# Output product of a tile issued after the turn of the probabilities, in a stream of local attention layers

## The chip, the cores and the metric

The kernel runs on one core of one Trainium2 chip. The metric is the device time of one launch in microseconds, as the median of several runs. A profile of one further execution is read beside it. Its clock counts from the first instruction, and its span is the time from the first instruction to the last.

## What is computed

The program is a block of several layers over 4 sequences of 1024 rows of 128 numbers: a feed-forward part, a distance attention, a feed-forward part, a pair of local attention layers, a causal attention, and the pair of local layers again. The change touches only the local layers, which run twice with the same weights. Each of the two layers of a pair computes this, in float32:

```
h = shift_token(x)                       # half of the columns from the row before
q, k, v = split(h @ wqkv, 3)             # 8 heads of 64
q = l2norm(q) * qs;  k = l2norm(k) * ksc
q, k = rotary_xpos(q, k)
sim  = (8 * q) . k                       # window of 64 rows, and the 64 rows ahead of it
attn = softmax(where(mask, -max, sim))
o = attn . v
x = x + o @ wo                           # the output product
h = layernorm(shift_token(x))
a, g = split(h @ w1 + b1, 2)
x = x + (a * gelu(g)) @ w2 + b2
```

## The kernel before

`local_layers` streams 64 tiles of 128 rows (32 tiles of each of two layers) through all five engines. Four tiles form a group. The program of each engine is a list of ticks, one for each tile, four ticks (r = 0 to 3) for each step. In the tick of a tile t every engine also works on older tiles: the scores of tile t-2, the turn of the probabilities and the weighted values of tile t-3, the output product of tile t-4, and once per step the feed-forward part of a group that is two or three groups old. The order within a tick is written by hand, one list per engine (the functions `ticks`), and semaphores hold the engines together. Steps run from 0 to 18 in each call: steps 0 to 2, 6 to 10 and 15 to 18 are unrolled, steps 3 to 5 and 11 to 14 stand in two hardware loops. The two calls of `local_layers` lie at about 770 to 1552 us and 2930 to 3706 us of the span.

The names that the prediction speaks of, with the lines of the profile:

- TensorE, in the order of a tick: `qk` (L929, queries and keys of the newest tile), `tq` (L945, turn of the rotated queries and keys), `values` (L938), `scores` (L955 puts the mask in, L961 adds the products), `project` (L999, the output product: four matmuls into columns 0 to 127 of `bank_ty`), `pt` (L973, the turn of the probabilities: eight transposes into `bank_pt`), `weighted` (L988, the weighted values into `bank_vo`). Besides, r = 3 has `up(ffn, 2)` (L1021) after `tq` and `t1` (L918, turn of the next group's rows) ahead of `weighted`; r = 2 has `t3` (L1010, turn of the normalised rows) ahead of `weighted` and `up(ffn, 0)`, `up(ffn, 1)` (L1021) behind it; r = 0 has `down` (L1029) ahead of `weighted`.
- VectorE in a tick: at r = 3 `hidden(ffn, 0)` and `hidden(ffn, 1)` (L1235), then `totals` (L1207, L1209), `normalised` (L1174, in the first six steps of a call only), `rotate` (L1189 to L1194, the last one writes `norm2`), at r = 3 `hidden(ffn, 2)` (L1235), then `residual` (L1214, adds the output product to H), `tops` (L1200 and L1202, row maxima of the scores, and scores minus maxima), at r = 0 `out` (L1242) and `row_moments`, at r = 1 `centred` (L1230).
- ScalarE in a tick: at r = 3 the first two `gates` (L1130), `attention_out` (L1121, writes attnT), `squares` (L1094, writes sq), `heads` (L1103, L1104, writes qT and kT), `values` (L1098), `turned_out` (L1117, copies `bank_pt` to probT), at r = 3 `columns` (L1088, writes hT), at r = 2 `t3` (L1125), `exp` (L1113), and at r = 2 a load of the Gelu table (L1161).
- GpSimd in a tick: `scale` (L852, probabilities times the inverse sums), `unit_rows` (L845), `rotated` (L873), `inverse_norms` (L878, L880).

Waits that bear on the change: `pt` waits for `scaled` (GpSimd's `scale`), for probT of the tile before, and at r = 3 for the third hidden part (`hid_ready`). `project` waits for attnT, and for the `residual` of the tile before. `residual` waits for `project`. `t1`, `t3` and `down` write the same bank as `project`, `bank_ty`, so each waits for `h1_ready`, which the `residual` of the same tick raises. `weighted` waits for probT. At r = 3 `qk` waits for `hidden(ffn, 0)`, and at r = 0 for `hT_ready`.

SyncE issues the DMAs that move values between the halves of the partitions (L812, L813) and that load shifted rows (L778 to L802). Their loads of rows wait for `h1_ready` or `out_ready` of whole groups.

Of the kernel before, what the change touches and what calls it, by code (L numbers as in the profile page):

```python
# [600 lines left out]
def local_layers(nc, c, d, moments=True):  # L601
# [17 lines left out]
    def tile(step, r, lag, depth):  # L619

        a = At()
        a.g, a.j = step + (r - lag) // G, (r - lag) % G
        a.t = a.g * G + a.j
        a.depth = depth
        if depth is None:
            if not 0 <= a.t < TILES:
                return None
            a.depth = a.t // NT
        return a

    def group(step, lag, depth):
        a = At()
        a.g, a.depth = step - lag, depth
        if depth is None:
            if not 0 <= a.g < ALL:
                return None
            a.depth = a.g // GROUPS
        return a
# [5 lines left out]
    def known(t, least=0):  # L644

        return not isinstance(t, int) or t >= least
# [13 lines left out]
    with ExitStack() as st:  # L660
# [112 lines left out]
        with nc.Block() as block:  # L773
# [140 lines left out]
            def _(pe):  # L914
                def t1(a):
                    pe.wait_ge(hs_loaded, 48 * a.g + 48)
                    for j in range(G):
                        m = pe.transpose(bank_ty[:, j * P:(j + 1) * P], hs[:, j, :], c.ident[:])  # L918
                    m.then_inc(t1_ready, 1)

                def qk(a, half_up):
                    if a.j == 0:
                        pe.wait_ge(hT_ready, a.g + 1)
                    if known(a.t, 1):
                        pe.wait_ge(turn_ready, 3 * a.t)
                    if half_up:
                        pe.wait_ge(hid_ready, CH * half_up.g + 1)
                    for half in range(2):
                        m = pe.matmul(bank_qk[:, half, :], hT[:, a.j * P:(a.j + 1) * P],  # L929
                                      w_qk[a.depth][:, half * 512:half * 512 + 512], start=True, stop=True)  # L930
                    m.then_inc(qk_ready, 1)

                def values(a):
                    if known(a.t, OT):
                        pe.wait_ge(attnT_ready, a.t - OT + 1)
                    elif a.t:
                        pe.wait_ge(v_out, a.t)
                    pe.matmul(bank_vo, hT[:, a.j * P:(a.j + 1) * P], w_v[a.depth][:], start=True, stop=True).then_inc(v_ready, 1)  # L938

                def tq(a):  # L940
                    pe.wait_ge(unit_ready, a.t + 1)
                    if known(a.t, 1):
                        pe.wait_ge(less_top_ready, a.t)
                    for s in range(2 * PAIRS):
                        m = pe.transpose(bank_qs[:, s // PAIRS, (s % PAIRS) * P:(s % PAIRS + 1) * P],  # L945
                                         rot[:, a.j, 2 * s:2 * s + 2, :].rearrange("p h d -> p (h d)"), c.ident[:])
                    m.then_inc(tq_ready, 1)

                def scores(a):
                    pe.wait_ge(qkT_out, 2 * a.t + 2)  # L950
                    if a.j == 0 and known(a.g, 1):
                        pe.wait_ge(kT_carried, a.g)
                    mask = band[:, 1, :] if a.j else band[:, bass.ds(a.g % 2, 1), :].rearrange(flat)
                    for bank in range(2):
                        pe.matmul(bank_qs[:, bank, :], c.ident_bf[:], mask, start=True, stop=False, skip_group_check=True)  # L955
                    for p in range(PAIRS):
                        for h in range(2):
                            rows = slice(64 * h, 64 * h + 64)
                            for w in range(2):
                                key = a.j * P + w * WIN  # L960
                                m = pe.matmul(bank_qs[64 * w:64 * w + 64, h, p * P:(p + 1) * P],  # L961
                                              qT[rows, a.j % 2, p, w * WIN:(w + 1) * WIN], kT[rows, p, key:key + 2 * WIN],
                                              start=False, stop=True, skip_group_check=True)
                    m.then_inc(s_ready, 1)

                def pt(a, ups):
                    pe.wait_ge(scaled, a.t + 1)
                    if known(a.t, 1):
                        pe.wait_ge(probT_ready, a.t)
                    if ups:  # L970
                        pe.wait_ge(hid_ready, CH * ups.g + CH)
                    for s in range(HEADS):
                        m = pe.transpose(bank_pt[:, s // 4, (s % 4) * P:(s % 4 + 1) * P], prob[:, a.j % 2, s, :], c.ident[:])  # L973
                    m.then_inc(pt_ready, 1)
# [19 lines left out]
                def project(a):  # L994
                    pe.wait_ge(attnT_ready, a.t + 1)
                    if known(a.t, 1):
                        pe.wait_ge(h1_ready, a.t)
                    for s in range(PAIRS):
                        m = pe.matmul(bank_ty[:, 0:P], attnT[:, a.j % 2, s, :], w_o[a.depth][:, s, :],  # L999
                                      start=(s == 0), stop=(s == PAIRS - 1))  # L1000
                    m.then_inc(y_ready, 1)
# [11 lines left out]
                def up(a, k, own=None):  # L1013
                    if k == 0:
                        pe.wait_ge(zT_ready, a.g + 1)
                        if own:
                            pe.wait_ge(turn_ready, 3 * own.t + 3)
                    if k == 2:
                        pe.wait_ge(hid_ready, CH * a.g + 2)
                    for g in (1, 0):  # L1020
                        m = pe.matmul(bank_up[k][:, g, :], w1[a.depth][:, g, k, :], zT[:], start=True, stop=True)  # L1021
                    m.then_inc(up_ready, 1)
# [10 lines left out]
                def ticks(step, depth):  # L1033
                    for r in range(G):
                        own, turned, out = tile(step, r, 0, depth), tile(step, r, PT, depth), tile(step, r, OT, depth)
                        scored = tile(step, r, TQ, depth)
                        ffn, ending = group(step, FFN, depth), group(step, DOWN, depth)
                        if own:
                            qk(own, ffn if r == 3 else None)
                        if scored:  # L1040
                            tq(scored)
                        if r == 3 and ffn:
                            up(ffn, 2)
                        if own:
                            values(own)
                        if scored:
                            scores(scored)
                        if out:
                            if r == 0 and own and known(step, 1):
                                pe.wait_ge(hT_ready, own.g + 1)  # L1050
                            if r == 1 and ending:
                                pe.wait_ge(out_ready, ending.g + 1)
                            if r == 3 and ffn:
                                pe.wait_ge(zT_ready, ffn.g + 1)
                            project(out)
                        if turned:
                            pt(turned, ffn if r == 3 else None)
                        if r == 3 and (ahead := group(step, -1, depth)):
                            if out:
                                pe.wait_ge(h1_ready, out.t + 1)  # L1060
                            t1(ahead)
                        if r == 2 and ffn:
                            t3(ffn, out)
                        if r == 0 and ending:
                            down(ending, out)
                        if turned:
                            weighted(turned, own)
                        if r == 2 and ffn:
                            up(ffn, 0, own)
                            up(ffn, 1)  # L1070
# [3 lines left out]
                for l in range(DEPTH):  # L1074
                    pe.wait_ge(w_in_loaded[l], 32)
                    pe.wait_ge(w_out_loaded[l], 80)
                over_steps(pe, ticks)

            @block.scalar
# [814 lines left out]
```

## Time and profile before

| what | value |
|---|---|
| median of 3 runs | 3728.84 us (3725.52 to 3732.86) |
| the profiled execution | 3723.46 us, span 3721.7 us |
| TensorE matmul, busy | 3207.6 us, 86% of the span |
| VectorE, ScalarE, GpSimd, busy | 57%, 56%, 46% of the span |
| local layers, first call (765 to 1552 us) | TensorE 669.1 us busy, VectorE 603.0, ScalarE 420.6, GpSimd 631.2 |
| local layers, second call (2925 to 3706 us) | TensorE 674.5 us busy, VectorE 597.5, ScalarE 422.5, GpSimd 625.0 |

The profiled execution is 5.4 us faster than the median of the runs. Busy time is a sum over the span: in the local layers several engines are busy for three quarters of the time and more, so the share of one engine does not say which of them sets the pace. That is read from the order of time in one group of four ticks: what each step waited for, and which engine had no wait. In the timelines a row has the start in us, the duration, engine, line, operation, written tile <- read tiles, shape and count, and in brackets the idle time before it with what ended that.

### The profile page before, as it was taken

The numbers are of one execution on the slowest core, as the hardware profiler recorded it, in microseconds if no ns is written. First come the engines' busy times: TensorE is split into PE (matmuls) and PEld (weight loads), VectorE is DVE, ScalarE is ACT, GpSimd is POOL, SyncE is SP. The second block draws the span as 40 slices with busy tenths as digits, with TensorE's granted clock in tenths as the row PEclk, the third lists the DMA queues.
The fourth block names the chain that finished last, engine by engine and source line by source line (L and its number), as shares of the span: only waits on it lengthen the run. The fifth ranks groups of instructions, "written<-read, shape, count | busy, mean of one in ns | idle before, by whom it ended". The sixth has DMA issues, their size and how long they took to land. (4 is left out here: it accounts for less than half of the span.)

```text
span 3721.7 us, 77077 instructions
## 1 busy us (share of the span) xinstructions
PE 3207.6 (86%) x28486; PEld 2018.8 (54%) x28612; DVE 2102.9 (57%) x4204; ACT 2087.8 (56%) x3388; POOL 1727.1 (46%) x1348
## 2 busy tenths in 40 slices
PE   6599999858889888579999999999998588899885
PEld 4222222635566666346666666666665355666663
DVE  4200000468887777455555555555556688777773
ACT  2499999335555555345555555555554355555552
POOL 1100000168888888223333333333332688888882
PEclk9799999979999999889999999999999799999998
DMA  1122221021111111000000000000000211111111
GB/s 34 22 37 39 36 38 25 7 83 38 34 35 35 35 34 30 14 9 10 6 6 8 6 6 8 6 8 6 6 8 2 85 35 34 35 35 35 34 31 32
DMA packets 124408, 95.75 MB, mean 26 GB/s; under 512 B 80448, under 2 KB 100544, under 8 KB 123968
## 3 DMA queue, kind: packets, MB, share of 16 engines
q1 hardware_dynamic: 122784, 89.41, 11.0%
q10 hardware_dynamic: 1440, 3.80, 0.3%
q8 instruction: 125, 2.05, 0.2%
q14 instruction: 59, 0.48, 0.0%
HBM read 22.90 MB, written 2.10 MB: 7 GB/s over the span
## 5 line engine op out<-in xcount | busy, mean ns | idle before, releaser
L1703 POOL TENSOR_SCALAR e<-e,inv 128x768 f32<-128x768 f32 (+7 forms) x512 | 375.0, 745 | 845.2 <-DVE inv L1599 845.2
L1668 ACT ACTIVATE e<-e,nmax 128x768 f32<-128x768 f32 (+7 forms) x512 | 396.0, 774 | 434.4 <-DVE e L1594 431.2
L530 ACT ACTIVATE e<-slot 128x1024 f32<-128x1024 f32 x512 | 472.6, 1091 | 38.5 <-PE slot L466 38.5
L1594 DVE TENSOR_SCALAR_CACHE_REDUCE e<-slot 128x768 f32<-128x768 f32 (+7 forms) x512 | 375.7, 753 | 161.4 <-PE slot L1504 161.4
L1515 PE MATMUL slot<-ident,e 128*128 128x128 f32 x2304 | 354.7, 281 | 32.5 <-DVE eT L1587 28.2
L880 POOL TENSOR_TENSOR inv_norm<-floored,minus_half 128x16 f32<-128x16 f32 x128 | 374.1, 2923 | 10.7
L1498 PE MATMUL slot<-key,q 64*128 64x512 f32 (+3 forms) x1536 | 317.2, 517 | 38.2 <-DVE e L1594 37.0
L1117 ACT ACTIVATE probT<-slot 128x1024 f32<-128x1024 f32 x128 | 131.0, 1023 | 372.1 <-PE slot L973 372.1
L852 POOL TENSOR_TENSOR prob<-prob,inv_total 128x1024 f32<-128x1024 f32 x128 | 242.7, 1896 | 200.8 <-DVE inv_total L1209 200.8
L873 POOL TENSOR_TENSOR rot<-cosine,sine 128x1024 f32<-128x1024 f32 x128 | 302.0, 2360 | 53.0 <-DVE sine L1191 52.8
L1587 DVE COPY eT<-slot 128x512 f32<-128x512 f32 (+3 forms) x384 | 237.8, 619 | 149.7 <-PE slot L1515 149.7
L1515 PEld LDWEIGHTS slot<-ident,e 128*128 128x128 f32 x2304 | 251.6, 141 | 113.1 <-issue 47.8
L1528 PE MATMUL slot<-eT,v 128*64 128x128 f32 x4608 | 307.8, 278 | 0.0
L929 PE MATMUL slot<-w_qk,hT 128*128 128x512 f32 x512 | 263.4, 638 | 32.2 <-DMA b<-in_local_b_dram 19.3
L481 PE MATMUL slot<-e,v 128*32 128x512 f32 x2048 | 277.1, 614 | 0.4 <-ACT e L530 0.4
L1528 PEld LDWEIGHTS slot<-eT,v 128*64 128x64 f32 x4608 | 246.3, 136 | 52.5 <-issue 52.4
L1662 ACT ACTIVATE eT<-slot 128x512 f32<-128x512 f32 (+3 forms) x384 | 164.1, 427 | 152.4 <-PE slot L1515 151.8
L466 PE MATMUL slot<-query,keys 36*128 36x512 f32 x1024 | 209.5, 474 | 45.1 <-DMA keys<-n_hl 31.8
L845 POOL TENSOR_TENSOR rot<-rot,inv_norm 128x1024 f32<-128x1024 f32 x128 | 243.5, 1902 | 0.3
L466 PEld LDWEIGHTS slot<-query,keys 36*128 36x128 f32 x1024 | 87.9, 187 | 267.1 <-ACT e L530 216.7
L541 DVE COPY oT<-slot 128x512 f32<-128x512 f32 x32 | 22.1, 692 | 365.6 <-PE slot L481 365.6
L449 POOL COPY v<-q_all 128x256 f32<-128x256 f32 (+1 forms) x16 | 6.4, 401 | 473.5 <-PE slot L481 450.4
(156 smaller groups left out, 6322.1 us busy)
## 6 DMA issues: line engine op xcount, KB each, us to landing
v_mix<-v SPq DMA_DIRECT2D x256, 128.0 KB, 2.3
w_qkv<-in_causal_w_dram SPq DMA_DIRECT2D x32, 192.0 KB
query<-q_hi SPq DMA_DIRECT2D x128, 32.0 KB
keys<-q_hi SPq DMA_DIRECT2D x128, 32.0 KB
query<-q_lo SPq DMA_DIRECT2D x128, 32.0 KB
keys<-q_lo SPq DMA_DIRECT2D x128, 32.0 KB
hs<-H SPq DMA_DIRECT2D x32, 128.0 KB
h1s<-H SPq DMA_DIRECT2D x32, 128.0 KB
```

Source lines behind the costliest of these rows:

```text
L466: m = pe.matmul(out[:, h, :], keys[k][p][rows, t * P:(t + 1) * P], query[k][p][rows, half * 512:half * 512 + 512], start=True, stop=True)
L481: m = pe.matmul(c.slots[3][32 * j:32 * j + 32, half, :], v[k][:, t, j, :], e[(n - 1 + j // 2) % E_RING][:, j % 2 * 512:j % 2 * 512 + 512], ...
L530: act.activation(e[n % E_RING][:], c.slots[n % RING][:].rearrange(flat), ACT.Exp, scale=2 * SCALE).then_inc(e_ready, 1)
L873: pool.tensor_tensor(rot[:, a.j, :, :].rearrange(flat), cosine[:], sine[:], ALU.add).then_inc(rot_ready, 1)
L880: pool.tensor_tensor(inv_norm[:], floored[:], minus_half[:].broadcast_to([P, 2 * HEADS]), ALU.pow)\
L929: m = pe.matmul(bank_qk[:, half, :], hT[:, a.j * P:(a.j + 1) * P], w_qk[a.depth][:, half * 512:half * 512 + 512], start=True, stop=True)
L1498: pe.matmul(c.slots[h][:, bank, 0:hi - lo], q[k][rows, i * P:(i + 1) * P], key[k][rows, lo:hi], start=True, stop=True)
L1515: m = pe.transpose(turn[:, bank, t * P:(t + 1) * P], e[n % RING][h][:, (at + t) * P:(at + t + 1) * P], c.ident[:])
L1528: m = pe.matmul(o[64 * h:64 * h + 64, i // 4, (i % 4) * P:(i % 4 + 1) * P], v[k][:, t, 64 * h:64 * h + 64], eT[n % RING][h][:, t * P:(t + ...
L1594: dve.tensor_scalar(e[n % RING][h][:, 0:cols], c.slots[h][:].rearrange(flat)[:, 0:cols], -1.0, None, ALU.mult, ALU.min, accum_out=nmax[:, ...
L1668: act.activation(part, part, ACT.Exp, bias=nmax[:, n, h:h + 1], scale=-1.0, accum_out=total[:, n, h:h + 1]).then_inc(e_ready, 1)
L1703: pool.tensor_scalar(part, part, inv[:, n, h:h + 1], 1.0, ALU.mult, ALU.mult).then_inc(scaled, 1)
```

## The change

In the tick of TensorE the call of `pt` is moved up, ahead of the waits and the call of `project`. Nothing else differs: no instruction is added or taken away, and the programs of VectorE, ScalarE, GpSimd and SyncE are the same row for row.

```diff
@@ -1045,6 +1045,8 @@
                             values(own)
                         if scored:
                             scores(scored)
+                        if turned:
+                            pt(turned, ffn if r == 3 else None)
                         if out:
                             if r == 0 and own and known(step, 1):
                                 pe.wait_ge(hT_ready, own.g + 1)
@@ -1053,8 +1055,6 @@
                             if r == 3 and ffn:
                                 pe.wait_ge(zT_ready, ffn.g + 1)
                             project(out)
-                        if turned:
-                            pt(turned, ffn if r == 3 else None)
                         if r == 3 and (ahead := group(step, -1, depth)):
                             if out:
                                 pe.wait_ge(h1_ready, out.t + 1)
```

TensorE at r = 1 of an unrolled step; L961 are the scores, L999 the output product, L973 the turn of the probabilities, L988 the weighted values:

```order
 L955 MATMUL slot<-band,ident_bf 128x512 x2
 L961 MATMUL slot<-kT,qT 64x128 x16
+L973 MATMUL slot<-ident,prob 128x128 x8
 L999 MATMUL slot<-w_o_59,attnT 128x128 x4
-L973 MATMUL slot<-ident,prob 128x128 x8
 L988 MATMUL slot<-probT,v_mix 64x64 x2
 L988 MATMUL slot<-probT,v 64x64 x2
```

The four matmuls of the output product now stand between the eight transposes and the weighted values, which read what the transposes wrote.

TensorE at r = 2 of an unrolled step, where L1010 turns the normalised rows into the bank of the output product:

```order
 L955 MATMUL slot<-band,ident_bf 128x512 x2
 L961 MATMUL slot<-kT,qT 64x128 x16
+L973 MATMUL slot<-ident,prob 128x128 x8
 L999 MATMUL slot<-w_o_59,attnT 128x128 x4
-L973 MATMUL slot<-ident,prob 128x128 x8
 L1010 MATMUL slot<-ident,z 128x128 x4
 L988 MATMUL slot<-probT,v_mix 64x64 x2
```

The transposes stood between the output product and the next use of its bank; now these two follow each other. At r = 3 it is the same with L918 in the place of L1010.

TensorE at r = 0 of an unrolled step, where L1029 is the second product of the feed-forward part:

```order
 L955 MATMUL slot<-band,ident_bf 128x512 x2
 L961 MATMUL slot<-kT,qT 64x128 x16
+L973 MATMUL slot<-ident,prob 128x128 x8
 L999 MATMUL slot<-w_o_59,attnT 128x128 x4
-L973 MATMUL slot<-ident,prob 128x128 x8
 L1029 MATMUL slot<-w_63,hid_107 128x128
 L1029 MATMUL slot<-w_63,hid_108 128x128
```

Here too the output product and the next user of `bank_ty` now stand side by side.

## Rows read from the trace of the kernel before

**Rows 1.** Busy us by stretch (one group): length, PE, PEld, DVE, ACT, POOL, granted clock, DMA

```profile
1083.00:1129.00 46.00, 41.73 (x425) 28.59 (x429) 36.61 (x52) 26.68 (x37) 39.48 (x24) 1.00 0.15 36
```

**Rows 2.** The tile probT: who waited for it, whole span, us and times

```profile
  PE slot L988: 88.8, 100
```

**Rows 3.** Timeline of PE, step 6, tick r = 1

```profile
1053.77 1.16 PE L999 MATMUL slot<-w_o,attnT 128*128 128x128 f32 x8
1054.76 1.04 PE L973 MATMUL slot<-ident,prob 128*128 128x128 f32 x8
1056.91 0.34 PE L988 MATMUL slot<-probT,v_mix 128*64 128x64 f32 x4 [1.11 <-ACT probT L1117]
...
1057.99 1.98 PE L929 MATMUL slot<-w_qk,hT 128*128 128x512 f32 x4
```

**Rows 4.** Timeline of DVE, the same tick

```profile
1053.53 1.21 DVE L1194 TENSOR_REDUCE norm<-sq 128x16 f32<-128x1024 f32 x1
1054.96 0.29 DVE L1214 TENSOR_TENSOR H<-slot,H 128x128 f32<-128x128 f32 x1 [0.22 <-PE slot L999]
```

**Rows 5.** Timeline of ACT, r = 1 and the start of r = 2

```profile
1055.84 1.02 ACT L1117 ACTIVATE probT<-slot 128x1024 f32<-128x1024 f32 x1 [2.76 <-PE slot L973]
1057.68 1.06 ACT L1113 ACTIVATE prob<-prob 128x1024 f32<-128x1024 f32 x1 [0.82 <-DVE prob L1202]
1058.64 0.58 ACT L1121 ACTIVATE attnT<-slot 128x512 f32<-128x512 f32 x1
1060.02 1.03 ACT L1094 ACTIVATE sq<-slot 128x1024 f32<-128x1024 f32 x1 [0.79 <-PE slot L929]
```

**Rows 6.** Timeline of PE, step 6, tick r = 2 to the start of r = 3

```profile
1064.76 1.09 PE L973 MATMUL slot<-ident,prob 128*128 128x128 f32 x8
1065.68 0.60 PE L1010 MATMUL slot<-ident,z 128*128 128x128 f32 x4
1068.04 3.70 PE L1021 MATMUL slot<-zT,w 128*128 128x512 f32 x8
1071.68 1.96 PE L929 MATMUL slot<-w_qk,hT 128*128 128x512 f32 x4
```

**Rows 7.** Timelines of POOL and DVE, tick r = 2

```profile
1062.80 1.90 POOL L852 TENSOR_TENSOR prob<-prob,inv_total 128x1024 f32<-128x1024 f32 x1
...
1064.99 0.28 DVE L1214 TENSOR_TENSOR H<-slot,H 128x128 f32<-128x128 f32 x1
...
1070.79 0.75 DVE L1235 SCALAR_TENSOR_TENSOR hid<-slot,small,gate 128x512 f32<-128x512 f32 x1 [3.12 <-ACT gate L1130]
```

**Rows 8.** Timeline of PE, step 6, tick r = 3 to the start of step 7

```profile
1078.49 1.16 PE L999 MATMUL slot<-w_o,attnT 128*128 128x128 f32 x8
1079.48 1.04 PE L973 MATMUL slot<-ident,prob 128*128 128x128 f32 x8
1080.36 0.60 PE L918 MATMUL slot<-ident,hs 128*128 128x128 f32 x4
1082.71 1.98 PE L929 MATMUL slot<-w_qk,hT 128*128 128x512 f32 x4
```

**Rows 9.** Timelines of DVE and ACT, r = 3 and the start of step 7

```profile
1078.19 0.74 DVE L1235 SCALAR_TENSOR_TENSOR hid<-slot,small,gate 128x512 f32<-128x512 f32 x1
1079.68 0.29 DVE L1214 TENSOR_TENSOR H<-slot,H 128x128 f32<-128x128 f32 x1 [0.74 <-PE slot L999]
...
1081.47 0.59 ACT L1088 ACTIVATE hT<-slot 128x512 f32<-128x512 f32 x1
1084.73 1.03 ACT L1094 ACTIVATE sq<-slot 128x1024 f32<-128x1024 f32 x1 [0.80 <-PE slot L929]
```

**Rows 10.** Timeline of PE and DVE, step 7, tick r = 0

```profile
1090.23 2.84 PE L1029 MATMUL slot<-w,hid 128*128 128x128 f32 x24
...
1089.56 0.29 DVE L1214 TENSOR_TENSOR H<-slot,H 128x128 f32<-128x128 f32 x1 [0.22 <-PE slot L999]
```

**Rows 11.** Timeline of PE, first call, step 3, tick r = 0

```profile
898.92 2.92 PE L1029 MATMUL slot<-w,hid 128*128 128x128 f32 x24 [0.51 <-DVE H L1214]
```

## The prediction

> **What bounds the kernel now.** The order of reading was: the table of busy time by stretch, to see whether one engine fills a group of four ticks; then what waits for probT, which is what the change is about; then the timelines of the engines, tick by tick, for one unrolled group (r = 1 to 3 of step 6, r = 0 of step 7).
>
> In a group of 46 us TensorE is busy for 41.73 us, GpSimd for 39.48, VectorE for 36.61 and ScalarE for 26.68, at a granted clock of 1.00 [rows 1]. No engine is full, so chains across engines set the pace. Over the span TensorE's weighted values wait 88.8 us in 100 places for probT [rows 2]: that is all that the new order could win. At r = 1 the gap is 1.11 us [rows 3]: the transposes (L973) start at 1054.76, ScalarE copies them from 1055.84 for 1.02 us [rows 5], and the weighted values start at 1056.91. The output product (L999) takes 0.99 us from its start to that of the transposes [rows 3], so it fits that gap almost exactly.
>
> The other half of the tick is on VectorE and ScalarE. VectorE has finished the norm sums by 1053.53 + 1.21 = 1054.74 [rows 4] and waits 0.22 us for the output product, whose residual starts at 1054.96; behind it in VectorE's list stand the row maxima, and behind those the exponentials (1057.68), attnT (1058.64) and the squares of the next tile (1060.02) on ScalarE [rows 5]. The squares wait only 0.79 us for TensorE: this loop has 0.8 us of slack.
>
> **The change, tick by tick.** TensorE issues the same instructions, so only starts move. Three distances come from the rows. The transposes take 0.88 us from start to the next start (1079.48 to 1080.36 [rows 8]). The residual starts 1054.96 - 1053.77 = 1.19 us after the output product when it waits for it [rows 3, 4]. The next user of the bank starts about 0.05 us after the end of the residual; this is a choice, taken from the 0.05 us between the end of probT and the weighted values [rows 3, 5].
>
> *r = 1.* The transposes take the place of the output product at 1053.77, 0.99 us earlier, and the weighted values and the next queries and keys move ahead with them, from 1057.99 to 1057.00. But the output product starts at 1053.77 + 0.88 = 1054.65, and the residual at 1055.84 instead of 1054.96, 0.88 us late. The exponentials follow 2.72 us behind the residual (1057.68 - 1054.96), so at 1058.56; attnT 0.96 later at 1059.52, busy for 0.58, so the squares start at 1060.10. They stood at 1060.02. TensorE would let them start 0.99 us earlier, and ScalarE lets them start 0.08 later. The scores wait for the kT that ScalarE makes behind the squares, so the 0.99 us is gone before the transposes of r = 2. Term: 0 (bounds: -0.99, if ScalarE were free in time, and +0.08).
>
> The Trainium skill, on its page Perfetto Trace Analysis, section Optimization Strategies, sets the goal of keeping the matmul engine as highly utilised as possible, and where it idles for other engines, of speeding up the engines that block the critical path. By its first half the filled gap would be a gain, as in the first rival below; the rows speak for the second half, since what is delayed is the engine that blocks.
>
> *r = 2.* The transposes start at 1064.76 [rows 6], 0.06 us after GpSimd's scaling ends (1062.80 + 1.90 = 1064.70 [rows 7]). They can't move up: GpSimd runs without a pause through this tick. The output product had fitted ahead of them; now it comes behind, at 1064.76 + 0.88 = 1065.64, and the residual at 1066.83. It stood at 1064.99 [rows 7], so 1.84 us late. Row maxima, exponentials, the table load and the first gate hang on it in one line, and hidden part 0 waited 3.12 us for that gate [rows 7]. It moves from 1070.79 to 1072.63, and the queries and keys of r = 3, which wait for it (it ended at 1071.54, they started at 1071.68 [rows 6]), to 1073.52. TensorE's own order alone would cost less: the turn of the normalised rows waits for the residual until 1066.83 + 0.28 + 0.05 = 1067.16, where it started at 1065.68, and with its 0.44 us (four transposes at the rate of eight in 0.88) the weighted values start at 1067.6 and not about 1066.95 (the up products at 1068.04 less 1.08, the distance at r = 1 [rows 3]). Term: +1.84 (bounds: +0.65 if only TensorE's order counted, +1.84).
>
> *r = 3.* Everything comes in 1.84 us late. The transposes wait for hidden part 2, which ended at 1078.19 + 0.74 = 1078.93 [rows 9]; the output product had filled that wait from 1078.49 [rows 8]. Now the transposes start at 1078.93 + 0.05 + 1.84 = 1080.82, the output product at 1081.70, the residual at 1082.89 (it stood at 1079.68 [rows 9], 3.21 late), the turn of the next rows at 1083.23. hT follows 1081.47 - 1080.36 = 1.11 us behind [rows 8, 9], at 1084.34, and ends at 1084.93, so the queries and keys of r = 0 start at about 1084.97 instead of 1082.71. The exponentials too are 3.21 late, and with attnT behind them they hold the squares until about 1087.15; these stood at 1084.73 [rows 9]. Shift at the end: 2.42. Term: 2.42 - 1.84 = +0.58 (bounds: +0.4 by TensorE alone, +1.4 if the whole delay of the residual came through).
>
> *r = 0.* With the squares, scores and transposes move by 2.42; the residual stood at 1089.56 [rows 10] and moves by 2.42 + 0.88 to 1092.86. The down product waits for it: 1092.86 + 0.29 + 0.05 = 1093.20 instead of 1090.23, 2.97 late. The weighted values and r = 1 follow it. Term: +0.55 (bounds: 0 and +0.88).
>
> The Trainium skill, same page, section Matmuls, says that independent matmul groups should rotate through different PSUM banks, so that the evacuation of one runs beside the next. The new order speaks against it at r = 0, 2 and 3, where the output product and the next group now share a bank back to back. By that rule alone the loss is the bank's waits, which is the second rival below; the rows add the line from the residual to the first gate.
>
> *Sum.* A group costs 0 + 1.84 + 0.58 + 0.55 = 2.97 us. Steps 3 to 15 have all four terms, 13 x 2.97 = 38.6 us a call. In steps 3 to 5 VectorE also normalises rows and is late by itself (in step 3 the down product already waited 0.51 us for the residual [rows 11]), so I take 0.8 off each, 2.4 in all (bounds 0 and 2.97 each). Step 1 has no feed-forward part, step 2 only r = 2 and 3 of it, step 16 drains: I give them 0.5, 2.4 and 3.0, the last as a whole group, since nothing newer fills the stream there. That is 38.6 - 2.4 + 5.9 = 42.1 us a call and 84 us for two. No DMA gets onto the path: SyncE's list is unchanged, the loads of rows wait for residuals that move with the tick, and the shifted rows of a group are read a step later. The other layers are untouched.
>
> The profiled execution took 3723.5 us, 5.4 below the median. 3723.5 + 84 = 3807.5, and at the median's level **3813 us**.
>
> **Rivals.**
>
> *The filled gap is real gain (faster).* TensorE sets the pace and the squares follow it. For it: the 88.8 us of waits, and a gap of the right size. Against it: the slack of 0.79 us ahead of the squares is smaller than the 0.88 us by which the residual moves. It decides there: were the slack some 1.1 us larger (squares needed by 1059.0 for the queries and keys at 1057.00, against 1060.10), r = 1 would keep its 0.99. If also GpSimd had room at r = 2, the price would be up to the whole 88.8 us: 3729 - 89 = 3640. With only the 18 ticks a call that have no second user of the bank, 36 us: 3693. Chance 0.04.
>
> *Only the bank's waits count (slower, but less).* If the line to the first gate at r = 2 had slack that I don't see, the terms are 0.65 + 0.58 + 0.55 = 1.8 a group: 26 x 1.8 + 2 x 4 = 55 us, 3784. For it: TensorE is the busiest engine. Against it: hidden part 0 has an end 0.14 us ahead of the queries and keys that need it. Chance 0.17.
>
> *Gains and losses cancel.* If r = 1 kept 0.99, and r = 2 cost just 0.65, the group would change by about +0.8, or less with r = 3 and r = 0 better than I think. Within 8 us in all: chance 0.04.
>
> The order of instructions shows that the change does what it says, so that it has no effect at all is no case here.
>
> **How the numbers follow.** The forecast, with all terms (3790 to 3838), has 0.75; the second rival (3768 to 3790) 0.17; cancelling 0.04; faster 0.04. The upper end is 4 us a group, with r = 3 at its bound of 1.4 and little taken off in the loops: 26 x 4 + 5 = 109, 3838. The lower end is 1.3 us a group, the second rival with r = 3 at 0.4 and r = 0 at 0.25: 26 x 1.3 + 5 = 39, 3768. The range 3768 to 3838 leaves out the two last cases and the tails. About 0.2% (8 us) is what a measurement of this kernel can tell from no change: faster 0.04, within 0.04, slower 0.92.
>
> **What would show it.** Right: at r = 1 TensorE's gap ahead of L988 almost gone, but a longer one ahead of the scores of r = 2 or of its transposes; VectorE's residual with waits for L999 in nearly every tick; L1010, L918 and L1029 of TensorE waiting for the residual; tick r = 2 (start of L929 to start of L929) longer than before by more than 2 us, GpSimd idle for longer. Wrong: squares that start 0.9 us earlier at r = 2 would show that the gap was the bound; the queries and keys of r = 3 waiting less than 0.3 us for hidden part 0 would show that the line to the gate had slack. A granted clock below 1.00 in the steady groups would be a cost that I have not counted.

## The result, and the profile after

The changed kernel takes 3820.8 us at the median (3819.52 to 3827.88, 4 runs) against 3727.2 us before: 1.0252 of it, 95% interval 1.024 to 1.0264. It is slower by 94 us; the forecast was 3813 us. The profiled execution has a span of 3819.0 us, 97.3 more than before. The ratios here and below leave out one execution of 8854.9 us of one kernel (`moments late` alone), whose other ten took 3715 to 3722.

The start of the queries and keys (L929) marks the ticks. From the timelines, for one unrolled group (steps 6 and 7 before, 7 and 8 after), in us from start to start:

| | r = 1 | r = 2 | r = 3 | r = 0 | group |
|---|---|---|---|---|---|
| before | 9.87 | 13.69 | 11.03 | 11.37 | 45.96 |
| after | 8.94 | 16.42 | 11.41 | 12.14 | 48.91 |
| forecast, from the shifts | 8.88 | 16.52 | 11.45 | 12.08 | 48.93 |

(The forecast's r = 1 is 9.87 - 0.99; r = 2 is 13.69 + 0.99 + 1.84; r = 3 has 2.26 - 1.84 and r = 0 2.97 - 2.26 on top. Starts are rounded, so neighbouring groups differ by 0.01 to 0.02 us.)

First, what the change wanted did come. The busy time by stretch of one group after (columns as in [rows 1]), and who waited for probT over the span, where [rows 2] stood:

```profile
1111.10:1160.06 48.96, 42.34 (x428) 28.58 (x429) 35.77 (x53) 26.62 (x36) 39.48 (x24) 1.00 0.15 34
...
  PE slot L988: 10.8, 42
```

The waits for probT fell from 88.8 to 10.8 us. The work of a group is nearly the same and the granted clock still 1.00; there is mostly more time without work in it. The list of all waits of TensorE over the span shows where it went. A line has who waited for whom, the sum in us, the times and the longest; before, then after:

```profile
PE slot L955 <- ACT kT L1104: 66.3, 99, 1.4
...
PE slot L973 <- POOL prob L852: 5.6, 13, 1.9
PE slot L973 <- DVE hid L1235: 5.4, 6, 0.9
...
PE slot L1029 <- DVE H L1214: 2.9, 4, 1.0
...
PE slot L929 <- DVE hid L1235: 2.2, 8, 0.3
```

```profile
PE slot L955 <- ACT kT L1104: 81.4, 100, 1.6
PE slot L973 <- POOL prob L852: 49.6, 37, 6.1
...
PE slot L1029 <- DVE H L1214: 24.4, 30, 1.5
PE slot L929 <- DVE hid L1235: 24.3, 27, 1.0
PE slot L973 <- DVE hid L1235: 20.8, 28, 1.5
...
PE slot L1010 <- DVE H L1214: 14.5, 30, 0.6
PE slot L918 <- DVE H L1214: 13.7, 28, 0.6
```

One kind of wait lost 78 us, and seven others, two of them new (L1010 and L918 for the residual), grew by 146 together. GpSimd's scaling also waited longer for the sums of VectorE, 290.7 us instead of 200.8. At r = 1, the timelines of TensorE, VectorE and ScalarE after (answering to [rows 3, 4, 5]):

```profile
1116.79 1.09 PE L973 MATMUL slot<-ident,prob 128*128 128x128 f32 x8
1117.72 1.06 PE L999 MATMUL slot<-w_o,attnT 128*128 128x128 f32 x8
1119.00 0.34 PE L988 MATMUL slot<-probT,v_mix 128*64 128x64 f32 x4 [0.22 <-ACT probT L1117]
1120.08 1.98 PE L929 MATMUL slot<-w_qk,hT 128*128 128x512 f32 x4
...
1118.81 0.29 DVE L1214 TENSOR_TENSOR H<-slot,H 128x128 f32<-128x128 f32 x1 [1.05 <-PE slot L999]
...
1121.53 1.06 ACT L1113 ACTIVATE prob<-prob 128x1024 f32<-128x1024 f32 x1 [2.59 <-DVE prob L1202]
1122.49 0.58 ACT L1121 ACTIVATE attnT<-slot 128x512 f32<-128x512 f32 x1
1122.97 1.01 ACT L1094 ACTIVATE sq<-slot 128x1024 f32<-128x1024 f32 x1
```

The gap ahead of the weighted values is 0.22 us and the queries and keys start 0.93 us early. The residual waits 1.05 us for the output product, not 0.22. The squares no longer wait for TensorE at all: they start 0.48 us behind attnT, 1122.97 - 1111.14 = 11.83 us after the tick began. Before it was 1060.02 - 1048.12 = 11.90 (1048.12 is the start of that tick). The gain ends there, and at the transposes of r = 2, which wait 1.12 us for GpSimd (next rows).

r = 2 and r = 3 after, TensorE, then VectorE and GpSimd (answering to [rows 6 to 9]):

```profile
1127.78 1.09 PE L973 MATMUL slot<-ident,prob 128*128 128x128 f32 x8 [1.12 <-POOL prob L852]
...
1130.15 0.66 PE L1010 MATMUL slot<-ident,z 128*128 128x128 f32 x4 [0.38 <-DVE H L1214]
...
1136.50 1.96 PE L929 MATMUL slot<-w_qk,hT 128*128 128x512 f32 x4 [0.99 <-DVE hid L1235]
...
1143.90 1.07 PE L973 MATMUL slot<-ident,prob 128*128 128x128 f32 x8 [0.53 <-DVE hid L1235]
...
1146.25 0.66 PE L918 MATMUL slot<-ident,hs 128*128 128x128 f32 x4 [0.38 <-DVE H L1214]
1147.91 1.98 PE L929 MATMUL slot<-w_qk,hT 128*128 128x512 f32 x4
...
1129.80 0.29 DVE L1214 TENSOR_TENSOR H<-slot,H 128x128 f32<-128x128 f32 x1 [1.69 <-PE slot L999]
...
1135.61 1.42 DVE L1235 SCALAR_TENSOR_TENSOR hid<-slot,small,gate 128x512 f32<-128x512 f32 x2 [3.12 <-ACT gate L1130]
...
1145.90 0.29 DVE L1214 TENSOR_TENSOR H<-slot,H 128x128 f32<-128x128 f32 x1 [2.14 <-PE slot L999]
...
1125.84 1.89 POOL L852 TENSOR_TENSOR prob<-prob,inv_total 128x1024 f32<-128x1024 f32 x1
```

The transposes of r = 2 start 0.05 us after GpSimd's scaling (1125.84 + 1.89 = 1127.73), then product, residual, and the line to hidden part 0, for which the queries and keys wait 0.99 us. From residual to hidden part 0 it is 5.81 us, where it was 1070.79 - 1064.99 = 5.80 [rows 7]: the line moved as a whole. At r = 3 VectorE stands idle for 2.14 us ahead of the residual. At r = 0, TensorE and VectorE after (answering to [rows 10]):

```profile
1156.13 2.92 PE L1029 MATMUL slot<-w,hid 128*128 128x128 f32 x24 [0.48 <-DVE H L1214]
...
1155.69 0.29 DVE L1214 TENSOR_TENSOR H<-slot,H 128x128 f32<-128x128 f32 x1 [1.05 <-PE slot L999]
```

### The profile page after: what moved, and what is told of

Read it like the earlier page. It is cut to its first block and busy times, and to the rows that moved or that the text cites. A ratio compares the mean times of both kernels' runs of the same rounds, so it can differ in the third digit from the quotient of the medians.

```text
span 3819.0 us, 77063 instructions
## 1 busy us (share of the span) xinstructions
PE 3230.8 (85%) x28486; PEld 2022.4 (53%) x28612; DVE 2085.0 (55%) x4204; ACT 2087.6 (55%) x3388; POOL 1726.8 (45%) x1348
## 5 line engine op out<-in xcount | busy, mean ns | idle before, releaser
L852 POOL TENSOR_TENSOR prob<-prob,inv_total 128x1024 f32<-128x1024 f32 x128 | 242.7, 1896 | 290.8 <-DVE inv_total L1209 290.7
L873 POOL TENSOR_TENSOR rot<-cosine,sine 128x1024 f32<-128x1024 f32 x128 | 301.5, 2355 | 53.4 <-DVE sine L1191 53.4
L929 PE MATMUL slot<-w_qk,hT 128*128 128x512 f32 x512 | 261.6, 635 | 52.7 <-DVE hid L1235 24.3
L1113 ACT ACTIVATE prob<-prob 128x1024 f32<-128x1024 f32 x128 | 135.4, 1058 | 252.6 <-DVE prob L1202 252.6
```

Source lines behind the costliest of these rows:

```text
L873: pool.tensor_tensor(rot[:, a.j, :, :].rearrange(flat), cosine[:], sine[:], ALU.add).then_inc(rot_ready, 1)
```

## The experiments

The kernel before was timed again on the same chip with each set: 3727.9 us at the median (15 runs) for the first four, 3726.7 (20 runs) for the next four, 3728.4 (16 runs) for `moments late` alone. Each ratio is to the kernel before of its own set.

**One tick at a time.** Four kernels start from the kernel before and move the transposes ahead of the output product at one r alone (here r = 1):

```diff
+                        if turned and r == 1:
+                            pt(turned, ffn if r == 3 else None)
                         if out:
...
-                        if turned:
+                        if turned and r != 1:
                             pt(turned, ffn if r == 3 else None)
```

> The transposes go ahead of the output product at r = 1 alone; r = 0, 2 and 3 keep the order of before. My theory: the tick r = 1 gets 0.9 us shorter and the next one 0.9 us longer, because the squares of r = 2 wait for attnT and the transposes of r = 2 for GpSimd's scaling; in all within 10 us of before (3727), with any loss from the drain of the stream. Rival (the filled gap is real gain): 0.93 us in 14 steps of two calls, 26 us faster, 3701.

> The transposes go ahead of the output product at r = 2 alone. My theory: the residual is 1.84 us late, and with it row maxima, exponentials, table load, first gate, hidden part 0 and the queries and keys of r = 3: 14 steps x 2 calls x 1.84 = 52 us slower, about 3780. Rival (only the bank's wait counts): 0.65 a step, 18 us, 3745.

> The transposes go ahead of the output product at r = 3 alone. My theory: they still wait for hidden part 2, the output product comes 1.4 us later, the turn of the next rows 1.0 us later, hT and the squares of r = 0 some 0.4 to 0.6 us later: 15 steps x 2 calls, 12 to 18 us slower, about 3742. Rival (only TensorE's own order counts): 0.2 us a step, 6 us, 3733.

> The transposes go ahead of the output product at r = 0 alone. My theory: the residual is 0.88 us late and the down product waits for it, 0.55 us a step and less in the steps that normalise rows: 13 to 16 us slower in two calls, about 3741. Rival (the gap ahead of the weighted values or of the next tick takes it up): 0, 3727. With r = 1, 2 and 3 the sum of the four should come to what the whole change costs, 93 us, but for the drain.

Measured, with the ticks of an unrolled group:

| moved at | time, us | ratio (95%) | r = 1 | r = 2 | r = 3 | r = 0 | group less 45.96 |
|---|---|---|---|---|---|---|---|
| r = 1 | 3731.9 | 1.001 (1.0001 to 1.0019) | 8.94 | 14.64 | 11.03 | 11.37 | +0.02 |
| r = 2 | 3773.8 | 1.012 (1.0104 to 1.0135) | 9.88 | 15.48 | 11.03 | 11.37 | +1.80 |
| r = 3 | 3757.6 | 1.0071 (1.0057 to 1.0085) | 9.87 | 13.70 | 11.41 | 11.48 | +0.50 |
| r = 0 | 3748.6 | 1.0055 (1.0041 to 1.0069) | 9.88 | 13.69 | 11.03 | 12.03 | +0.67 |

At r = 1 the tick gets 0.93 us shorter and the next 0.95 longer: the first rival is out. At r = 2 the step pays 1.80, as the line to the gate asks, and not 0.65. The four sum to 2.99 us a group, where the whole change has 2.95: in these groups the terms are separate. In whole times they sum to 4 + 46 + 30 + 21 = 101 us against 94. The moves at r = 3 and r = 0 cost more than was expected of them, 30 and 21 us instead of 12 to 18 and 13 to 16. The group explains only about 13 of the 30 us at r = 3 (0.50 x 26). Most of the rest lies in steps 3 to 5, which also normalise rows. They cost 3.28, 2.13 and 2.13 us in the first call, and the transposes wait 1.99 us there for hidden part 2, where it is 0.53 in a group as above. Another part lies in the drain, the steps in which the last tiles leave the stream, and a part of the 3.28 came with a granted clock of 0.71 over the last 5.9 us of one tick, so the 30 is not fully settled.

**The line without the bank.** The kernel before, with two sums on VectorE ahead of the row maxima:

```diff
+                        if r == 2 and ffn:
+                            dve.tensor_reduce(spare[:, 0:16], angles[:, 0:4, :, :, :].rearrange("p t x y d -> p (t x y) d"), AX.X, ALU.add)
+                            dve.tensor_reduce(spare[:, 16:24], angles[:, 4:6, :, :, :].rearrange("p t x y d -> p (t x y) d"), AX.X, ALU.add)
                         if scored := tile(step, r, TQ, depth):
                             tops(scored)
```

> The kernel before, with two idle sums on VectorE (1024 and 512 columns, into a tile that nobody reads) ahead of the row maxima at r = 2 in the steps with a feed-forward part. TensorE's order and the residual's place stay as before, so nobody waits for the bank; only the line from the row maxima to the first gate starts some 1.7 us later. My theory: 1.7 us a step in 14 steps of two calls, 48 us slower, about 3775. Rival (only the bank's waits count): the line has slack, 0, 3727.

Measured: 3778.4 us, 1.0146 (1.013 to 1.0161), 52 us slower. TensorE's timeline at r = 2 (lines are one higher here):

```profile
1073.68 0.60 PE L1011 MATMUL slot<-ident,z 128*128 128x128 f32 x4
1076.04 3.70 PE L1022 MATMUL slot<-zT,w 128*128 128x512 f32 x8
1081.41 1.96 PE L930 MATMUL slot<-w_qk,hT 128*128 128x512 f32 x4 [1.67 <-DVE hid L1236]
```

The turn of the rows has no wait for the bank, and still the queries and keys wait 1.67 us for hidden part 0; the tick is 15.41 us long, 1.72 more than before. The two sums hold the row maxima back by the same 1.72 us (from 1073.20 to 1074.92). So the row maxima at r = 2 have next to no slack, and the second rival is out.

**What holds r = 2 when r = 1 gets shorter.** By the rows it is two things: the squares, behind the late residual, and GpSimd's scaling. Four kernels take them away, one by one and together. `tops first` puts the residual of r = 1 behind the row maxima on VectorE; `moments late` moves the row sums of the feed-forward part behind the sums of the probabilities of r = 1, so that GpSimd starts earlier:

```diff
-                        if ended:
+                        if ended and r != 1:
                             residual(ended)
                         if scored := tile(step, r, TQ, depth):
                             tops(scored)
+                        if ended and r == 1:
+                            residual(ended)
```

```diff
                             totals(turned)
+                        if r == 1 and ffn:
+                            row_moments(ffn)
...
-                        if r == 0 and ffn:
-                            row_moments(ffn)
```

> Transposes first at r = 1 alone, and at r = 1 VectorE takes the row maxima ahead of the residual, so that they no longer wait for the output product. The squares of r = 2 should start about 1 us earlier than before. My theory: the transposes of r = 2 are still held by GpSimd's scaling, so little is left: 0 to 6 us faster than before, about 3724. Rival (the squares alone held it): 0.9 us in 14 steps of two calls, 25 us faster, 3702.

> As r1_tops_first, and the row sums of the feed-forward part go from the end of r = 0 to behind the sums of the probabilities of r = 1 on VectorE, so that GpSimd can start its scaling about 1.2 us earlier and is done with that of r = 2 earlier too. My theory: both holders are gone, and the gain of r = 1 comes through in part, until VectorE's own line at r = 2 holds: 0.5 to 0.65 us a step, 14 to 18 us faster than before, about 3711. Rival (something else holds r = 2): no faster than r1_tops_first.

> The two changes of VectorE's order from r1_moments with TensorE's order of before. My theory: the output product is then ahead of the transposes at r = 1, so the queries and keys of r = 2 start when they did; 2 to 6 us faster than before, about 3723. Rival (the order on VectorE alone makes the gain): as fast as r1_moments.

> As r1_moments, but with the residual of r = 1 ahead of the row maxima again, so GpSimd is done earlier and the squares of r = 2 are held as in pt_first_r1. My theory: both holders have to go; the scores of r = 2 end when they did before, and the tick r = 2 takes back what r = 1 gives: 3724 to 3731, within 4 us of before. Rival (GpSimd alone holds r = 2): as fast as r1_moments, 3691.

| transposes first at r = 1 | tops first | moments late | time, us | ratio (95%) | r = 1 | r = 2 |
|---|---|---|---|---|---|---|
| yes | no | no | 3731.9 | 1.001 (1.0001 to 1.0019) | 8.94 | 14.64 |
| yes | yes | no | 3723.3 | 0.9991 (0.9982 to 1.0) | 8.94 | 14.67 |
| yes | no | yes | 3718.1 | 0.9973 (0.9964 to 0.9983) | 8.93 | 14.41 |
| yes | yes | yes | 3691.0 | 0.9906 (0.9891 to 0.9921) | 8.94 | 13.55 |
| no | yes | yes | 3717.5 | 0.9971 (0.9961 to 0.998) | 9.88 | 13.55 |

With `tops first` alone the squares are free and wait for TensorE again, but the transposes wait for GpSimd (ScalarE and TensorE, r = 2; lines of ScalarE and VectorE are two higher in these kernels):

```profile
1107.51 1.03 ACT L1096 ACTIVATE sq<-slot 128x1024 f32<-128x1024 f32 x1 [0.36 <-PE slot L929]
...
1113.21 1.09 PE L973 MATMUL slot<-ident,prob 128*128 128x128 f32 x8 [0.92 <-POOL prob L852]
```

With `moments late` alone GpSimd is no longer waited for, but the squares hang on attnT (1104.51) again:

```profile
1104.99 1.01 ACT L1096 ACTIVATE sq<-slot 128x1024 f32<-128x1024 f32 x1
...
1109.60 1.04 PE L973 MATMUL slot<-ident,prob 128*128 128x128 f32 x8
```

With both, neither wait is there, and r = 2 is as short as before and shorter:

```profile
1098.91 1.02 ACT L1096 ACTIVATE sq<-slot 128x1024 f32<-128x1024 f32 x1 [0.36 <-PE slot L929]
...
1103.54 1.04 PE L973 MATMUL slot<-ident,prob 128*128 128x128 f32 x8
...
1110.44 1.96 PE L929 MATMUL slot<-w_qk,hT 128*128 128x512 f32 x4
```

So each of the two alone holds the tick, and only with both away does the 0.93 us of r = 1 stay. This kernel, 36 us faster than before, beats the kernel before and the changed one. Of the 36, the order on VectorE alone gives 9 (last line of the table, where 2 to 6 was expected), and TensorE's order at r = 1 on top of it 26 (3717.5 to 3691.0), which is what the first rival had priced that gap at. The group is 1.07 us shorter, where 0.5 to 0.65 was expected: VectorE's line at r = 2 was freer than I took it to be (see the last section). `moments late` alone was 10 us faster than before, where I had set a bound of 4. The interval of `tops first` alone touches 1.0, so it is not told from no change.

## Why the prediction was right

*r = 1, term 0.* Right: +0.02 alone. The slack of 0.79 us against the delay of 0.88 was enough to lose the gain, as forecast, but GpSimd is a second holder that is enough by itself. The forecast had GpSimd at r = 2 and in the first rival, and not in this term; in the changed kernel it is the one that is waited for last.

*r = 2, term +1.84.* Right: +1.80 alone, and 1.72 with the line delayed by two sums and no wait for the bank. The rule of the Trainium skill (page Perfetto Trace Analysis, section Matmuls) that independent matmul groups should rotate through the banks names a cost that is there (14.5 us of waits for L1010 over the span), but at r = 2 it lies beside the line to the gate and does not set the time.

*r = 3, term +0.58, and r = 0, term +0.55.* Nearly right: together 1.13 forecast, 0.38 + 0.77 = 1.15 in the changed kernel. Alone they cost 0.50 and 0.67. What holds these two ticks (hidden part 2, then the bank) is read from the rows; no run takes it apart.

*The steps around them.* Steps 6 to 14 cost 2.88 to 3.00 us each in both calls, against the 2.97 of the sum. Here are the 8 us by which the forecast fell short. I took 0.8 us off for each of the steps 3 to 5, reasoning that VectorE is late by itself there. They cost nearly as much as the others, 2.47, 2.91 and 2.94 us in the first call, 8.3 where I had 6.5: from 939.76 to 988.26 it was 48.50 us for step 4, and it is 998.71 - 947.30 = 51.41 after. But it is another sum. By the kernels that move one tick, steps 4 and 5 cost 0.0 at r = 1, 0.8 at r = 2, 2.1 at r = 3 and 0.8 at r = 0, together 3.7 and not 2.9, so the terms are not separate there. At r = 2 VectorE's lateness does hide 1 us, as I had reasoned; at r = 3 it costs more than that, and that the whole comes near 2.95 again is a coincidence. From r = 3 to r = 0 VectorE has no slack, so the late residual of r = 3 passes through to the residual of r = 0, which then doesn't even wait for its product (VectorE and TensorE of the changed kernel, step 4):

```profile
956.00 0.27 DVE L1214 TENSOR_TENSOR H<-slot,H 128x128 f32 x1
...
956.43 2.92 PE L1029 MATMUL slot<-w,hid 128*128 128x128 f32 x24 [1.46 <-DVE H L1214]
```

And the drain: from the queries and keys of the last tile to the first turn of the next layer (L1319) it was 1589.47 - 1490.23 = 99.24 us, and is 1637.68 - 1532.62 = 105.06: 5.8 us more. About 0.4 of that is the r = 3 term of step 15, so 5.4 stand against my 3.0. Of the 5.8, 4.1 are there by the last transposes at r = 2, which start 1569.70 - 1532.62 = 37.08 us behind those queries and keys, and started 1523.25 - 1490.23 = 33.02 behind them; in what follows TensorE's clock has a part (last section). Both terms were choices without a walk through their own rows. They make 2 x (1.8 + 2.4) = 8 us; the sum of 84 with them is 92. The profile agrees: the two calls, from the first to the last start of L929, and their drains are 40.1 + 5.8 + 41.1 + 5.6 = 92.6 us longer, and the other 4.7 of the 97.3 us lie ahead of and between the two calls, where the change alters nothing.

## What to carry to other kernels

A wait of the busiest engine is worth filling only with work that nobody needs soon. The output product looked free to move, but it starts a chain on another engine (residual, row maxima, exponentials, squares) with less slack (0.79 us) than the move costs it (0.88 us), and a second holder (GpSimd) stood behind the first. And ask what the work was filling where it stood: at r = 2 and r = 3 the output product had run while the transposes waited for GpSimd and for hidden part 2, and these are the places where the move cost most (46 and 30 us alone). Walk such a move to the point where the next tick starts on each engine, and in every kind of tick; and where two engines hold, free both, since one alone shows almost nothing.

## What the runs showed of the hardware

In the drain TensorE's clock fell for a few us. In the first call of the changed kernel the last transposes at r = 2 waited 6.05 us for GpSimd and then took 1.97 us, where they take 1.09 at a granted clock of 1.00 (2.4 GHz). The granted clock of the 6.3 us from their start (timeline row, and row by stretch) is 0.57, so most of that time was at the lower level, 1.2 GHz:

```profile
1569.70 1.97 PE L973 MATMUL slot<-ident,prob 128*128 128x128 f32 x8 [6.05 <-POOL prob L852]
...
1569.70:1576.00 6.30, 5.91 (x52) 5.26 (x52) 0.29 (x1) 2.09 (x3) 0.00 (x0) 0.57 0.00 0
```

This is a part of what the drain cost there. From these transposes to the up products (L1021) it is 1576.04 - 1569.70 = 6.34 us, and it is 1131.82 - 1127.78 = 4.04 at r = 2 of the group above, at a clock of 1.00.

The length of the wait does not decide it, though. In the kernel before, the same transposes ran at the full clock in the first call, behind a wait of 1.92 us, and at the lower one in the second call, behind a wait of 1.21 us:

```profile
1523.25 1.09 PE L973 MATMUL slot<-ident,prob 128*128 128x128 f32 x8 [1.92 <-POOL prob L852]
...
3661.04 1.97 PE L973 MATMUL slot<-ident,prob 128*128 128x128 f32 x8 [1.21 <-POOL prob L852]
```

The granted clock of the 6.3 us from there is 1.00 in the first call and 0.68 in the second. In the second it had fallen already at the output product ahead of them, which took 1.87 us (at 3657.96) where it took 1.16 in the first (at 1520.17). TensorE had been busy for about half of the 8 us ahead of them in both calls (4.2 of 8.2 and 4.5 of 8.0 us). What made the difference stays open.

The time of the four subtractions that centre rows on VectorE (z) follows the end of GpSimd's neighbouring addition (L873). They took 2.73 us before (from 1057.56), 1.91 in the changed kernel, 1.77 in the fastest one and 1.11 with `moments late` alone, each in one group as above. In the first three they end 0.87 us after that addition does (1060.29 against 1059.42, 1123.32 against 1122.45, 1098.86 against 1097.99); in the last the addition had ended before they began. Where the first of the four began 0.15 us ahead of the addition (`tops first`, at 1290.42), they took 3.18 us and ended 0.62 us behind it. These are the rows of the changed kernel and of `moments late` alone:

```profile
1121.41 1.91 DVE L1230 TENSOR_SCALAR z<-h1s,means,inv_dev 128x128 f32<-128x128 f32 x4
...
1120.09 2.36 POOL L873 TENSOR_TENSOR rot<-cosine,sine 128x1024 f32<-128x1024 f32 x1
```

```profile
1103.43 1.11 DVE L1232 TENSOR_SCALAR z<-h1s,means,inv_dev 128x128 f32<-128x128 f32 x4
...
1100.80 2.38 POOL L873 TENSOR_TENSOR rot<-cosine,sine 128x1024 f32<-128x1024 f32 x1
```

The Trainium skill, on its page SBUF — State Buffer, section Who interferes with whom, says that GpSimd's one pair of ports is also the second pair of VectorE, that a VectorE instruction of this kind can take both pairs, and that whichever of the two engines issues second is then blocked until the first is done. The ends 0.87 us behind GpSimd's agree with that. So when VectorE's or GpSimd's order moves, these 1.1 to 3.2 us move too, and part of the gain of the fastest kernel beyond its expectation may lie there; no run here took that apart.
